# Layer norm's normalising pass on ScalarE, statistics at a chunk's head, x loaded a chunk further ahead

**Profiler page.** One profiled execution on the slowest core, in us unless ns is written; L12 is line 12 of the kernel. 1 busy time (PEld: TensorE's weight loads), 2 busy tenths in 40 slices (PEclk: granted clock), 3 DMA queues, 4 the chain that ended last, 5 costly groups with the idle time before them and its releaser, 6 DMA issues.

```text
span 829.7 us, 13759 instructions
## 1 busy us (share of the span) xinstructions
PE 706.6 (85%) x4446; PEld 504.9 (61%) x4446; DVE 622.0 (75%) x1345; ACT 348.0 (42%) x658; POOL 392.6 (47%) x402
## 2 busy tenths in 40 slices
PE   4699979797979897841049999999999999999997
PEld 3344435343534444231037988979798897988986
DVE  4858888978897875858829778695976959688572
ACT  2356646454646464626025243251523425143330
POOL 1045555545554565521131844818275381835515
PEclk9699989899989998955559999999999999999999
DMA  6552554246425443140010543615345251533403
GB/s 181 135 137 79 126 152 123 77 123 170 108 79 127 126 129 131 36 138 10 0 51 0 128 83 102 100 54 94 70 114 95 88 72 53 128 76 107 51 8 45
DMA packets 58693, 76.88 MB, mean 93 GB/s; under 512 B 7168, under 2 KB 46080, under 8 KB 58624
## 3 DMA queue, kind: packets, MB, share of 16 engines
q1 hardware_dynamic: 46368, 59.64, 26.2%
q0 software_dynamic: 12288, 16.79, 12.2%
HBM read 38.12 MB, written 16.78 MB: 66 GB/s over the span
## 4 chain that ended last, share of the span: by engine, by line
PE 70%; DVE 21%; issue 4%; POOL 3%; ACT 1%; DMA 1%; SPq 0%; DVEq 0%; POOLq 0%; ACTq 0%
PE bank L1168 22%; PE bank L1152 22%; PE bank L916 5%; PE bank L935 3%; PE bank L949 3%; PE bank L900 3%; PE bank L953 2%; DVE copies L1470 2%; DVE xn L1211 2%; DVE maxes L1283 2%; PE bank L887 2%; DVE bn L1200 2%; PE bank L1135 2%; PE bank L958 2%; DVE rt L1313 1%
## 5 line engine op out<-in xcount | busy, mean ns | idle before, releaser
L1168 PE MATMUL bank<-w2s,hid 128*128 128x256 f32 x1536 | 193.1, 285 | 3.9 <-issue 3.9
L1168 PEld LDWEIGHTS bank<-w2s,hid 128*128 128x128 f32 x1536 | 186.5, 192 | 7.2 <-issue 6.8
L1688 POOL TENSOR_TENSOR sq<-ex 128x512 f32<-128x512 f32 x128 | 138.0, 1093 | 109.5 <-ACT ex L681 109.3
L1152 PE MATMUL bank<-xt,w1s 128*128 128x512 f32 x768 | 188.4, 400 | 0.0
L1152 PEld LDWEIGHTS bank<-xt,w1s 128*128 128x128 f32 x768 | 142.3, 189 | 32.0
L837 ACT ACTIVATE hact<-bank,b1c 128x512 f32<-128x512 f32 x128 | 88.1, 689 | 107.6 <-DVE hid L1629 54.6
L1283 DVE TENSOR_REDUCE maxes<-bank 128x3 f32<-128x462 f32 (+1 forms) x192 | 102.0, 579 | 27.5 <-PE bank L916 26.6
L1764 POOL TENSOR_TENSOR carrier<-carrier 128x1 f32<-128x1 f32 x72 | 36.0, 500 | 159.6 <-DVE tok_next L1590 118.3
L1784 POOL DMA_INDIRECT out_dram<-y,tok_now x64 | 100.0, 1562 | 13.8 <-issue 11.2
L1629 DVE TENSOR_TENSOR hid<-hact,hid 128x512 fp32r<-128x512 f32 x128 | 94.4, 737 | 1.2
L681 ACT ACTIVATE ex<-bank 128x512 f32<-128x512 f32 x128 | 72.7, 592 | 42.8 <-PE bank L935 42.3
(11 more groups left out here) (177 smaller groups left out, 893.8 us busy)
## 6 DMA issues: line engine op xcount, KB each, us to landing
qs<-qhi SPq DMA_DIRECT2D x64, 128.0 KB, 2.4
w1raw<-w_dram SPq DMA_DIRECT2D x8, 1024.0 KB, 8.1
w2raw<-w_dram SPq DMA_DIRECT2D x8, 1024.0 KB, 5.5
ks<-kst SPq DMA_DIRECT2D x96, 48.0 KB, 2.0
xc<-x_dram SPq DMA_DIRECT2D x8, 512.0 KB, 4.3
qs<-qlo SPq DMA_DIRECT2D x32, 128.0 KB, 2.4
xr<-x_dram SPq DMA_DIRECT2D x8, 512.0 KB, 4.8
out_dram<-x SPq DMA_DIRECT2D x8, 512.0 KB, 4.8
```

The lines of the kernel that those rows point to most:

```text
L1152: last = pe.matmul(HIDB[k % 4][:, :], w1s[a][:, at:at + P], xt[b][:, d, h * CT:(h + 1) * CT], start=(i == 0 and d == 0), stop=(i == 2 and ...
L1168: last = pe.matmul(YB[n % 2][:, 0:D], hid[a][:, m, n * P:(n + 1) * P], w2s[b][:, m * D:(m + 1) * D], start=(m == 0 and i == 0), stop=(m == ...
L1688: pool.tensor_tensor(sq[:, (quad % 2) * 4 + 2 * i + part, :], e, e, ALU.mult)\
```

**Timings so far.**

| what | value |
| --- | --- |
| time, median of 3 runs | 829.64 us (829.54 to 830.16) |
| the profiled execution's own time | 831.54 us |
| its span in the profile | 829.7 us |
| busy: TensorE matmul | 706.6 us, 85% |
| busy: VectorE | 622.0 us, 75% |
| busy: ScalarE | 348.0 us, 42% |
| busy: GpSimd | 392.6 us, 47% |
| mean granted clock of TensorE | 0.918 |

**Computes.**

```python
def _layernorm(x, axis=-1, eps=1e-05):
    m = jnp.mean(x, axis=axis, keepdims=True)
    v = jnp.var(x, axis=axis, keepdims=True)
    return (x - m) / jnp.sqrt(v + eps)
...
x = x + _L0_xattn_ref(_layernorm(x, axis=-1), ctx_1024, ...)   # x (4, 1024, 256), ctx (4, 154, 256)
x = x + _L0_ffn_ref(_layernorm(x, axis=-1), ...)
```

**Change tried.** The pass that subtracts the mean and multiplies by rstd moves from VectorE, one tensor_scalar for each tile, to ScalarE, one activation for each tile with scale rstd and bias -mean * rstd; GpSimd computes that bias. The first norm's tiles stand in slots 8 to 11, the second norm's in slots 1 and 2. VectorE takes the first norm's statistics at the head of a chunk and not behind the maxima, GpSimd its rstd behind the first group of squares and not behind the third. The block of x for chunk g+3 is loaded in chunk g, where it was that for g+2.

```diff
--- before.py
+++ after.py
@@ -218,6 +218,9 @@
         idle = sb("idle", [P, 1], f32, att)
         eps = sb("eps", [P, TPC], f32, att)
         minus_half = sb("minus_half", [P, TPC], f32, att)
+        minus_one = sb("minus_one", [P, TPC], f32, att)
+        minus_mean = sb("minus_mean", [P, 2, TPC], f32, att)
+        shift = sb("shift", [P, 2, TPC], f32, att)
         xr = sb("xr", [P, TPC, D], f32, att)
         ks = sb("ks", [P, NPAIR, 3 * P], f32r, att)
         vst = sb("vst", [P, 2, D], f32, att)
@@ -422,7 +425,7 @@
             negmaxT_ready: 2, m_stacked[0]: 32, m_stacked[1]: 32, score_full: 48, exp_done: 48, sq_done: 32,
             av_done: 8, o_copied: 8, ot_ready: 8, rs_ready: 2, res_ready: 2, x1_ready: 2,
             ln2_stats: 2, ln2_rstd: 2, x2n_ready: 2, x2T_ready: 4, x1_stored: 32,
-            x2n_stored: 32, dve_step: DVE_STEPS, pool_step: 4,
+            x2n_stored: 32, dve_step: DVE_STEPS, pool_step: 8,
         }.items()} | {"quads": 2 * NQUAD}
 
 
@@ -554,6 +557,8 @@
             sp.dma_start(sq[96:128, 0:6, :].rearrange("p a c -> p (a c)"), ck_d)\
               .then_inc(ks_const_in, 16)
             load_x(1, 1)
+            tally.next(xn_ready)
+            load_x(2, 0)
             tally.next(kst_ready)
             for quad in (0, 1):
                 stack_keys(quad)
@@ -570,10 +575,9 @@
                     load_w1(0)
                     load_w2(0)
                 before = tally.n.get("score_full", 0)
-                tally.add(xn_ready)
-                if has["load"]:
-                    tally.wait(xn_ready, tally.n["xn_ready"])
-                    load_x(g + 2, parity)
+                if g + 3 < NCH:
+                    tally.next(xn_ready)
+                    load_x(g + 3, 1 - parity)
                 if has["finish"]:
                     if has["route"]:
                         tally.next(x1_ready)
@@ -651,6 +655,26 @@
                 act.activation(vst[:, :, :], filled[:, :].rearrange("p (a e) -> p a e", a=2),
                                ACT.Copy).then_inc(v_staged, 1)
 
+            def normalise(k, t, to, src, done):
+
+                last = act.activation(to[:, t, :], src[:, t, :], ACT.Identity,
+                                      bias=shift[:, k, t:t + 1], scale=rstd[:, k, t:t + 1])
+                if t == TPC - 1:
+                    last.then_inc(done, 1)
+                    tally.add(done)
+
+            def first_norm(parity, t):
+                if t == 0:
+                    tally.next(ln1_rstd)
+                normalise(0, t, xn, xc[:, parity], xn_ready)
+
+            def second_norm(t):
+                if t == 0:
+                    tally.next(ln2_rstd)
+                    tally.wait(x2n_stored, tally.n["x2n_stored"])
+                    tally.add(x2n_stored, 16)
+                normalise(1, t, x2n, x1, x2n_ready)
+
             def norm_turned():
                 for d in range(KD):
                     act.activation(xnT[:, d, :], take(d)[:, :], ACT.Copy).then_inc(xnT_ready, 1)
@@ -706,6 +730,8 @@
                                take(0)[:, P:2 * P].rearrange("p (t e) -> p t e", e=32)[:, :, 0:NE],
                                ACT.Copy).then_inc(logits_ready, 1)
 
+            for t in range(TPC):
+                first_norm(0, t)
             def split_w1(first=0, end=PIECES):
 
                 if first == 0:
@@ -740,6 +766,8 @@
             act.activation(cb[:, :], osb[:, 0, :, :].rearrange("p q c -> p (q c)")[:, 0:B_ALL],
                            ACT.Copy)
             maxima()
+            for t in range(TPC):
+                first_norm(1, t)
 
             def chunk(b, g, parity, has):
                 for slot in range(3 * NQUAD):
@@ -755,6 +783,11 @@
                             norm_turned()
                         if slot == 1:
                             queries()
+                    if has["route"] and slot in (1, 2):
+                        for t in (0, 1) if slot == 1 else (2, 3):
+                            second_norm(t)
+                    if has["load"] and slot >= 8:
+                        first_norm(parity, slot - 8)
                     if has["route"] and slot == 3:
                         route_turned()
                     if has["finish"] and 4 <= slot < 4 + TPC:
@@ -1195,7 +1230,8 @@
                 for s in events:
                     tally.wait(s, tally.n.get(s.name, 0))
 
-            def statistics(k, src, done):
+            def statistics(k, src, done, taken):
+                so_far(taken)
                 for t in range(TPC):
                     step(dve.bn_stats(bn[:, k, t, :], src[:, t, :]))
                 settle()
@@ -1204,23 +1240,11 @@
                     last = dve.bn_aggr(mv[:, k, t, :], bn[:, k, t, :])
                 last.then_inc(done, 1)
                 tally.add(done)
-
-            def normalise(k, to, src, rstd_sem, done):
-                tally.next(rstd_sem)
-                for t in range(TPC):
-                    last = dve.tensor_scalar(to[:, t, :], src[:, t, :], mv[:, k, t, 0:1],
-                                             rstd[:, k, t:t + 1], ALU.subtract, ALU.mult)
-                last.then_inc(done, 1)
-                tally.add(done)
+                tally.add(taken)
 
             def first_statistics(parity):
                 tally.next(xc_in[parity], 16)
-                statistics(0, xc[:, parity], ln1_stats)
-
-            def first_norm(parity):
-                so_far(xnT_ready)
-                normalise(0, xn, xc[:, parity], ln1_rstd, xn_ready)
-                tally.add(xnT_ready, KD)
+                statistics(0, xc[:, parity], ln1_stats, ln1_rstd)
 
             def keys():
                 tally.next(khi_ready, KD)
@@ -1322,7 +1346,7 @@
                 tally.add(res_ready)
 
             def residual():
-                so_far(res_ready, x1_stored)
+                so_far(res_ready, x1_stored, x2n_ready)
                 tally.next(xr_in, 16)
                 dve.tensor_tensor(x1[:, :, :].rearrange("p t d -> p (t d)"),
                                   res[:, :, :].rearrange("p h d -> p (h d)"),
@@ -1331,13 +1355,8 @@
                 tally.add(x1_ready)
                 tally.add(x1_stored, 16)
                 so_far(x1_ready)
-                statistics(1, x1, ln2_stats)
-
-            def second_norm():
-                so_far(x2n_stored, x2T_ready)
-                normalise(1, x2n, x1, ln2_rstd, x2n_ready)
-                tally.add(x2n_stored, 16)
-                tally.add(x2T_ready, KD)
+                statistics(1, x1, ln2_stats, ln2_rstd)
+                tally.add(x2n_ready)
 
             def low_w(i, raw, halves, hi_ready, lo_ready):
 
@@ -1393,7 +1412,6 @@
 
             dve.memset(vmain[:, :, :].rearrange("p h r -> p (h r)"), 0.0)
             first_statistics(0)
-            first_norm(0)
             dve.wait_ge(first_in, 16 * FIRST_LOADS)
             keys()
             dve.wait_ge(kst_clear, 1)
@@ -1406,19 +1424,16 @@
             dve.wait_ge(vrem_const, 1)
             values()
             first_statistics(1)
-            first_norm(1)
 
             def chunk(b, g, parity, has):
-                if has["route"]:
-                    second_norm()
+                if has["load"]:
+                    first_statistics(parity)
                 if has["prepare"]:
                     queries()
                 if has["finish"]:
                     tally.add(av_done, NQUAD)
                 if has["prepare"]:
                     maxima(place_values=(parity == 0 and has["finish"]))
-                if has["load"]:
-                    first_statistics(parity)
                 if has["spread"]:
                     early_scores()
                 if has["finish"]:
@@ -1426,24 +1441,20 @@
                 if has["spread"]:
                     for i in range(PIECES):
                         low_w(i, w1raw, w1s, w1hi_ready, w1lo_ready)
-                if has["load"]:
-                    first_norm(parity)
-                    if parity == 0:
-                        keys()
+                if has["load"] and parity == 0:
+                    keys()
                 if has["finish"]:
                     residual()
                 if has["load"] and parity == 0:
                     stage_keys()
 
             every_chunk(tally, chunk)
-            second_norm()
             rescale()
             so_far(rs_ready, x1_ready)
             dve.tensor_tensor(res[:, :, :], ot[:, :, 0:DH],
                               rs[:, :].rearrange("p (h a) -> p h a", a=1)
                               .broadcast_to([P, TPC * H, DH]), ALU.mult).then_inc(res_ready, 1)
             residual()
-            second_norm()
 
 
             attention_over(dve)
@@ -1668,14 +1679,20 @@
                 for s in events:
                     tally.wait(s, tally.n.get(s.name, 0))
 
-            def deviations(k, stats, done):
+            def deviations(k, stats, done, used):
 
                 tally.next(stats)
```

(22 more changed lines are left out.)

**Forecast.** The prediction took attention to run at the pace of TensorE, which waits for VectorE at chunk borders. Its terms, 10 + 5 + 2 + 4 - 2 - 3 = 16 us gained, gave 813.5 us, range 804 to 823.

**Outcome.** Faster: a run takes 3.5% less time than it did.

The changed kernel took 801.51 us (median of 4 runs, 800.44 to 803.87) against 829.9 us for the kernel before beside it: a ratio of 0.9649, 95% interval 0.963 to 0.9668.

A forecast was written before the change was run, and what follows sets the result against it.

The forecast's parts named there:

- the clock: In attention, TensorE gets more granted clock because it stops less often: an estimated gain of 4 us.
- the last chunk: Slot 1 of the last chunk: ScalarE stops for rstd and holds the exponentials behind it, 2 us of loss.
- the price on ScalarE: Eight added tiles a chunk at about 0.40 us, mostly fitting into idle time: about 3 us of loss in all.
- The waits for xn: TensorE's waits for the normalised x, 12.5 us: 10 us gained by moving xn's pass earlier; the opening's wait stays.
- Maxima and klo: Chunk borders: residual and keys come about 3 us earlier, gaining 5 of 9.3 us and 2 of 3.1 us.
- The x2n wait of 5.5 us: TensorE's last wait for x2n, 5.5 us, was to stay, since ScalarE stops for rstd in the last chunk.
- a rival: Score and exponential exchange over two banks lacks room; about 50 added tiles each delay TensorE 0.40 us: 835 us; slower 0.06.

**Why the prediction was wrong.**

The change took 28.4 us (829.9 to 801.51, ratio 0.9649, interval 0.963 to 0.9668); 16 were forecast. The direction held, and so did the gain in TensorE's waits for the normalised x (xn), the score maxima and the low half of the keys (klo). Three terms of the sum were off: the clock, the last chunk and the price on ScalarE. And the second norm's pass was given no gain, though without its move nearly the whole gain is lost.

**Main cause.** VectorE went through one chain at the end of a chunk and the head of the next: the first norm's pass (its result is xn), residual, statistics, a wait for rstd from GpSimd, the second norm's pass (x2n), low halves of the queries, maxima. TensorE waits on it in two places, for xn and for the first maxima. The change takes both passes, and the wait for rstd, out of it. That this is the cause, and that it takes both, is shown by kernels in the same old order of statistics and loads: xn's pass alone on ScalarE took 826.95 us and x2n's alone 825.39, against 830.45 us for the kernel before, but both together 803.35, against 831.0. Alone they bring 3.5 and 5.1 us, together 27.7. With xn alone moved, TensorE's waits for the maxima grew from 9.3 to 18.3 us: the stop moved to the next place on the same chain. What both bring beyond the sum lies at the entries to even chunks, where the kernel before stopped for xn: the three together, each from slot 8 of one chunk to slot 8 of the next, took 115.9 us before, 114.6 with xn's pass moved, 117.3 with x2n's, and 101.7 with both. At the two entries to odd chunks, where it stopped for klo and the maxima, the single gains of 5.6 and 4.2 us add up to the 9.7 us of both. The place in the chain counts for more than VectorE's load: with the first norm's pass left on VectorE but put ahead of the rescaling, and the second's on ScalarE, the kernel took 807.88 us, 6.4 above the changed kernel. The new order of statistics and loads was a side matter (803.35 with the old, 801.51 with the new, intervals overlapping).

**The waits for xn: 10 us forecast, 10.8 measured (12.5 to 1.7).** The size was right. At the three entries to even chunks 11.9 us went; the wait in the opening, which the forecast left as it was, grew from 0.6 to 1.7 us. But the reason given for the gain was not whole: the forecast credited it to xn's pass, and without x2n's pass leaving too it is nearly all lost again (824.62 us with the second norm's pass alone put back on VectorE in the changed kernel). It priced the second pass at nothing but a loss in the last chunk.

**Maxima and klo: 5 and 2 us forecast, 3.5 and 3.1 measured.** Right in sum (7 and 6.6). The forecast called the entries with the staging of keys even; with chunks counted from 0 they are the odd ones.

**The clock: 4 us forecast, 8.2 measured.** This term was mis-sized; the forecast worked it out from no row. The same 4446 matmuls were busy 706.6 us before and 698.4 after. At the entry to chunk 4 the granted clock behind a stop of 3.88 us was 0.81 and is 1.00, and the same matmuls took 1.5 us less (11.84 to 10.33 us). Filler matmuls in the kernel before, in place of a stop of 4.39 us, made the identical stretch behind it 3.40 us long where it was 5.66, and the whole kernel 3.8 us faster. At these two places a stop of about 4 us cost 1.5 and 2.3 us more than its length.

**The last chunk: 2 us of loss forecast, 3.8 us of gain measured.** The step that failed furthest: "ScalarE now stops for rstd in slot 1 of the last chunk and holds the exponentials behind it". It does stop, for 3.16 us. But in the kernel before it stopped there too, and longer: 7.0 us for the softmax scores of the router, which stood on VectorE behind the wait for rstd and the x2n pass. The kernel before, and then the changed one:

```profile
314.16 3.43 DVE L1211 TENSOR_SCALAR x2n<-x,mv,rstd 128x256 f32<-128x256 f32 x4 [1.50 <-POOL rstd L1677]
...
317.85 0.44 DVE L1360 TENSOR_TENSOR scores<-logits,best 128x160 f32<-128x160 f32 x1
...
318.39 0.34 ACT L721 ACTIVATE exps<-scores 128x160 f32<-128x160 f32 x1 [7.04 <-DVE scores L1360]
```

```profile
288.45 1.09 ACT L660 ACTIVATE x2n<-x,shift,rstd 128x256 f32<-128x256 f32 x2 [3.16 <-POOL shift L1693]
```

With that pass gone TensorE's wait for the exponentials fell from 4.9 to 2.0 us, and the stretch between the maxima's transposes before the last chunk and the router's matmuls in it went from 33.4 to 29.6 us. The single moves bear this out: with x2n alone on ScalarE the wait was 2.0 us and the stretch 30.2, with xn alone 5.3 and 33.3. The x2n wait of 5.5 us, which the forecast put in the same sentence, isn't in that slot but behind the last chunk; the two waits there went from 2.7 and 5.5 to 3.7 and 3.4 us.

**ScalarE's price: 3 us forecast, nothing seen.** The tile was priced at 0.40 us from a copy of 272 columns; it took 0.59. The Trainium skill, ScalarE: Activation LUTs, in the section What ACT_TABLE_LOAD costs, gives 186 ns and 0.833 ns for a column, and about 93 ns more for each pointer operand (a scale or a bias that is read as one value for each partition); with two of those, 585 ns is the estimate for 256 columns, and the trace has 586. Yet slots 8 to 11 ahead of chunk 4 took TensorE 6.18 us with the four tiles and 6.20 without. The room was there, and ahead of the even chunks used up: with every normalising activation done twice, slot 8 to the transposes of xn took 8.18 us at that place where it was 6.40, and the kernel 819.77 us.

Added up in the forecast's terms, the runs show 10.8 + 3.5 + 3.1 + 8.2 + 2.7 = 28.3 us, with nothing for ScalarE. The 2.7 us are TensorE's idle time in the last chunk's stretch; the rest of its 3.8 us are faster matmuls, and the clock term has those. That is 12.3 us above the forecast of 16: 4.7 in the last chunk, 4.2 of clock, 3 of ScalarE and 0.4 of waits. The two profiled spans differ by 31.1 us; the last 2.8 of these are smaller stops, among them 0.9 us less of waits for x2n. That 28.3 is so near to the 28.4 us of the timing is in part luck, as the terms are read from one profiled execution of each kernel.

The forecast named a rival, 835 us by a jam of scores and exponentials if each of some 50 added tiles delayed TensorE. There are 64 tiles, and with one in a slot the jam did not come about.

**What to carry to other kernels.**

Two passes that stand in series on one engine, each with a consumer waiting behind it, are to be priced together: take one away and the stop moves to the next consumer, and the waits in the profile show only the first. Here the two moves brought 3.5 and 5.1 us alone and 27.7 together. Before calling a wait a loss, look for what the same engine waited for at that place before the change. And a stop of TensorE can be worth more than its length: behind two stops of about 4 us the matmuls ran at a lower granted clock and took 1.5 and 2.3 us more.

**What the runs showed of the hardware.**

The same VectorE pass over four tiles of 128 x 256 took 1.37 us with GpSimd idle and 4.33 us beside four GpSimd squares that took 4.18 us. Here is the first, in the kernel before, where GpSimd ran nothing, and then the second, with the first norm's pass alone on ScalarE:

```profile
241.75 1.37 DVE L1211 TENSOR_SCALAR x2n<-x,mv,rstd 128x256 f32<-128x256 f32 x4
...
192.24 4.33 DVE L1242 TENSOR_SCALAR x2n<-x,mv,rstd 128x256 f32<-128x256 f32 x4 [2.02 <-POOL shift L1704]
192.24 4.18 POOL L1716 TENSOR_TENSOR sq<-ex 128x512 f32<-128x512 f32 x4 [0.23 <-issue]
```

The activation that replaces it took 583 to 602 ns in all 64 cases, whatever GpSimd did. So a tile that looks 0.18 us dearer on ScalarE than on VectorE with GpSimd quiet (0.59 against 0.41) was 0.5 us cheaper beside the squares (0.59 against 1.08). In the kernel before the median tile of the first norm took 1.12 us and that of the second 0.41. The Trainium skill, SBUF — State Buffer, in the section SBUF: two separate sides, says that VectorE in a two-port performance mode and GpSimd share a port pair that one instruction holds to its end while the other blocks, and that ScalarE never waits on it. The stretched pass agrees with the first and the steady time of the activation with the second; no trace here shows the ports, or the mode of the pass.
